# Five of eight sums of MLP weights moved into batch 0, and the rows of the next batch prepared one step sooner, in a cross-attention layer with a Strassen-like MLP

## The chip, the cores and the metric

One core of one Trainium2 chip runs the whole program. The metric is the device time of one execution in microseconds (us), as the median of several runs. The engines are TensorE (PE; its weight loads are PEld), VectorE (DVE), ScalarE (ACT), GpSimd (POOL) and SyncE (SP), which issues nearly all DMAs. Each engine works through its own queue in order and waits on semaphores. TensorE's clock has two levels, 1.2 and 2.4 GHz; the granted clock of the profile is the share of the higher one.

## The reference, cut to what matters

```
def forward(x, xf_1, xf_2, ...):
    x = x + cross_attention(layer_norm(x), xf_1, ...)
    x = x + cross_attention(layer_norm(x), xf_2, ...)
    h = layer_norm(x, ln_mlp_scale, ln_mlp_offset)      # x: 4 batches x 512 rows x 512
    h = gelu(h @ w_fc1 + b_fc1) @ w_fc2 + b_fc2         # w_fc1: 512 x 2048, w_fc2: 2048 x 512
    return x + h
```

Only the MLP (the last three lines) is touched. Its products are made in float32 quality from float16 halves: each operand is split into a high half and a low half, and three float16 products stand for one.

## The kernel before, in words

Attention of both layers runs first, tile by tile (16 tiles of 128 rows). From about 584 us on the MLP runs, batch by batch (512 rows each).

**Batch 0** is plain. For each block f of 128 hidden units (16 of them) PE makes `fc1(f)` (12 matmuls of 512 columns), then `fc2(f-1)` (12 more). Between the two, block f passes along a chain: ACT applies gelu, POOL makes the float16 high half (`gh`, L635), DVE makes the low half (`g_lo`, L1244), and only then PE may start `fc2(f)`. The order on PE is fc1(f), fc2(f-1), fc1(f+1), fc2(f), so the chain of f has the time of fc2(f-1) and fc1(f+1). Meanwhile ACT and DVE split the weights of later blocks (`w_hi` L728, `w_lo` L1083), and POOL, DVE and ACT prepare the rows of batch 1: statistics and normalising (`rows_step` on DVE, `rstd_mlp` and `affine_mlp` on POOL), four differences of row quarters (`terms` on DVE), their halves (`terms_hi` on ACT, `terms_lo` on POOL), and a transposing DMA (`turn_terms` on SP).

**Batches 1 to 3** use a Strassen-like scheme with seven products in place of eight: `fc1_pair(b, i)` makes two blocks of hidden units (i and i+8) from seven quarter-size products (6 matmuls of 256 columns each), between which the quarters of fc2 of the blocks before are set. There are eight pairs in a batch. DVE combines the products by adds that read the accumulators (L1022), ACT applies gelu to each half, POOL and DVE split it as before. The scheme needs, for each pair i, four sums of weight quarters. They are made once, for batch 1, and kept for batches 2 and 3:

- `load_raw(i)` on SP reads the weights of pair i again into `w_raw` (part of `ls`);
- `weight_sums(i)` on POOL makes four sums or differences (L553 to L559) into `w_sum`;
- `sums_hi(i)` on ACT (L713) and `sums_lo(i)` on DVE (L1018) split them into float16 halves in buffer `sum_halves(i)`.

There is one `w_raw` and one `w_sum`: the load of sum i+1 waits for POOL's sum i, and POOL's sum i+1 waits for `sums_lo(i)`. Before the change, sum 0 is made in two pieces at POOL steps 5 and 11 of batch 0 and split at step 12; sum 1 is begun at POOL steps 14 and 15 and split in pair 0 of batch 1; sums 2 to 7 are made at the POOL steps of pairs 0 to 5, and each sum i+1 is split in pair i, that is just ahead of the pair that uses it.

In `fc1_pair` PE waits for the sum of its pair ahead of the second product:

```
if b == 1:
    pe.wait_ge(s_slo, i + 1)
```

The rows of batch b+1 are prepared during batch b at steps that a number f = 0 to 15 sets: two steps to a pair, one for each half. On DVE `rows_step(b, 2 * i)` stands ahead of the adds that make the first gelu's input, and `rows_step(b, 2 * i + 1)` at the end of the pair. ACT's `terms_hi` stands between the two gelus of pairs 3 and 6. PE starts a batch only when both transposing DMAs of its rows (`turn_terms(b, 0)` and `turn_terms(b, 1)`) have landed.

Of the kernel before, what the change touches and what calls it, by code (L numbers as in the profile page):

```python
# [7 lines left out]
ALU = mybir.AluOpType  # L8
# [47 lines left out]
def program(nc, x_d, ctx_d, w_d, vec_d, rows_d, w12_d, y_d):  # L56
    with ExitStack() as ctx:
# [258 lines left out]
        def _(sp):  # L316
# [90 lines left out]
            for l in range(LAYERS):  # L407
# [62 lines left out]
                else:  # L470
                    sp.wait_ge(s_L, 2 * (base + T))
                    for n in range(WPARTS):
# [4 lines left out]
                        src = w12_d[:, FC * BLK + n * WB * BLK:FC * BLK + (n + 1) * WB * BLK]  # L477
                        sp.dma_start(mblk[:, at:at + WB, :].rearrange("p k n -> p (k n)"), src).then_inc(s_w2[n], 16)
            load_raw(0)
            turn_terms(1, 0)  # L480
            load_raw(1)
            turn_terms(1, 1)
            load_raw(2)
            load_raw(3)
            store_rows(0)
            load_raw(4)
            load_raw(5)
            turn_terms(2, 0)
# [11 lines left out]
        def _(pool):  # L500
# [42 lines left out]
                    g.tensor_tensor(xe[:, 1, 2 * BLK:NE * P], xt[:, 2 * BLK + HB:4 * BLK], xe[:, 0, 2 * BLK:NE * P],  # L543
                                    ALU.subtract).then_inc(s_elo, 1)

            def weight_sums(i, first):
                a11, a12 = w_raw[:, 0, 0:HB], w_raw[:, 0, HB:2 * HB]
                a21, a22 = w_raw[:, 1, 0:HB], w_raw[:, 1, HB:2 * HB]
                if first:
                    pool.wait_ge(s_raw, 32 * (i + 1))  # L550
                    if i:
                        pool.wait_ge(s_slo, i)
                    g.tensor_tensor(w_sum[:, 0], a21, a22, ALU.add).then_inc(s_wchain, 1)  # L553
                    g.tensor_tensor(w_sum[:, 2], a11, a21, ALU.subtract)
                else:
                    pool.wait_ge(s_wchain, 2 * i + 1)
                    g.tensor_tensor(w_sum[:, 1], w_sum[:, 0], a11, ALU.subtract).then_inc(s_wchain, 1)
                    pool.wait_ge(s_wchain, 2 * i + 2)
                    g.tensor_tensor(w_sum[:, 3], a12, w_sum[:, 1], ALU.subtract).then_inc(s_wsum, 1)  # L559
# [69 lines left out]
            for n in range(B * FC):  # L629
                b, f = divmod(n, FC)  # L630
                k = TPB * (b + 1)
                pool.wait_ge(s_gelu, n + 1)
                if n >= 2:
                    pool.wait_ge(s_fc2, n - 1)
                g.tensor_scalar(gh[:, n % 2, 0], g32[:, n % 2], up[:, UP_G:UP_G + 1], 1.0,  # L635
                                ALU.mult, ALU.mult).then_inc(s_ghi, 1)
                if b + 1 < B:
                    if f in (1, 2):
                        rstd_mlp(k + f - 1)
                    if f in (7, 8):  # L640
                        rstd_mlp(k + f - 5)
                    if f in (3, 4):
                        affine_mlp(k + f - 3)
                    if f in (9, 10):
                        affine_mlp(k + f - 7)
                    if f in (6, 12):
                        terms_lo(2 * b + f // 12, True)
                    if f in (7, 13):
                        terms_lo(2 * b + f // 13, False)
                if n in (5, 11):  # L650
                    weight_sums(0, n == 5)
                if n in (14, 15):
                    weight_sums(1, n == 14)
                if b == 1 and f % 2 == 0 and f // 2 + 2 < NF:
                    weight_sums(f // 2 + 2, True)
                    weight_sums(f // 2 + 2, False)
                if f >= 12:
                    add_crow_mlp(TPB * b + f - 12)

        @block.scalar  # L660
        def _(act):
# [136 lines left out]
            for n in range(FC):  # L798
# [13 lines left out]
                        w_hi(k)  # L812
                if n in (6, 12):
                    terms_hi(n // 12)
                if n == 12:
                    sums_hi(0)
            for b in range(1, B):
                for i in range(NF):
                    k = NF * (b - 1) + i
                    n = FC * b + 2 * i  # L820
                    act.wait_ge(s_prod, PRODUCTS * k + 1)
                    if k:
                        act.wait_ge(s_comb, SUMS * (k - 1) + 3)
                    a.activation(p1, kvp[0][:, 0:HB], ACT.Copy).then_inc(s_p1, 1)
                    act.wait_ge(s_comb, SUMS * k + 4)
                    gelu(g32[:, 0], g32[:, 0], i).then_inc(s_gelu, 1)
                    if b + 1 < B and i in (3, 6):
                        terms_hi(2 * b + i // 6)
                    if b == 1 and i + 1 < NF:
                        sums_hi(i + 1)  # L830
                    act.wait_ge(s_comb, SUMS * k + 7)
                    gelu(g32[:, 1], g32[:, 1], NF + i).then_inc(s_gelu, 1)

        @block.vector
        def _(dve):
# [421 lines left out]
            for f in range(FC):  # L1257
# [7 lines left out]
                for k in late_blocks(f):  # L1265
                    w_lo(k)
                rows_step(0, f)
                if f == 12:
                    sums_lo(0)
            dve.wait_ge(s_xlo, ATT)  # L1270
            for b in range(1, B):
                for i in range(NF):
# [17 lines left out]
                    dve.wait_ge(s_g, n)  # L1290
                    add(g32[:, 1, HB:2 * HB], acc[1][:, 0:HB], t5, SUMS * k + 5)
                    add(u2, acc[1][:, 0:HB], u2, SUMS * k + 6)
                    g_lo(n)
                    if i == 0:
                        tile_y(b - 1, 0)
                    dve.wait_ge(s_prod, PRODUCTS * k + 7)
                    add(g32[:, 1, 0:HB], acc[1][:, 0:HB], u2, SUMS * k + 7)
                    if b == 1 and i + 1 < NF:
                        sums_lo(i + 1)
                    if i == 0:  # L1300
                        for q in range(1, TPB):
                            tile_y(b - 1, q)
# [316 lines left out]
```

## Time and profile before

| | |
|---|---|
| median of 3 runs | 938.07 us (936.57 to 940.96) |
| the profiled execution | 940.05 us |
| its span in the profile | 938.2 us |
| mean granted clock of TensorE | 0.995 |
| PE busy | 903.9 us (96%) |
| DVE busy | 687.2 us (73%) |
| ACT busy | 406.9 us (43%) |
| POOL busy | 414.6 us (44%) |

The span runs from the first to the last instruction; the 1.85 us between it and the time of the profiled execution lie around the program. A busy PE is one that has a matmul in flight, at whichever of its two clocks, so a stage can lose time both by idle stretches and by matmuls that take longer.

### The profile page before, as it was taken

To read this page: it belongs to the slowest core of one execution; us is meant where nothing else is said; L and a number is where in the kernel's file an instruction comes from. 1 tells how busy PE (TensorE), PEld (TensorE's weight loads), DVE (VectorE), ACT (ScalarE), POOL (GpSimd) and SP (SyncE) were. 2 spreads that over 40 slices of the span, in tenths; PEclk is the share of its full clock that TensorE was granted. 3 is DMA by queue.
4 is the path that set the end of the run, shared out by engine and by line. 5 is a ranking of instruction groups with operands and counts; after the bars stand their busy time and mean duration, and the time that the engine had idled before them with its cause. 6 is when DMAs were issued, how large, how long until landed. Compare 5 with 4: busy or idle time off the path is not lost.

```text
span 938.2 us, 13391 instructions
## 1 busy us (share of the span) xinstructions
PE 903.9 (96%) x4617; PEld 521.9 (56%) x4617; DVE 687.2 (73%) x1201; ACT 406.9 (43%) x1044; POOL 414.6 (44%) x432
## 2 busy tenths in 40 slices
PE   8999999999999999999999999999987899998998
PEld 6788534444445888734444444444454556665664
DVE  4998888887766898888888877578476657665445
ACT  1384475555553276277555556444222222221211
POOL 0581115464531770113556763265665654552113
PEclk9999999999999999999999999999999999999999
DMA  9835423456876516312344668502221221203001
GB/s 325 319 127 187 104 65 90 80 88 133 184 173 175 203 64 208 88 19 46 72 96 96 132 140 205 175 1 63 62 91 39 69 40 45 40 15 72 1 1 45
DMA packets 159048, 97.98 MB, mean 104 GB/s; under 512 B 129922, under 2 KB 130562, under 8 KB 157956
## 3 DMA queue, kind: packets, MB, share of 16 engines
q1 hardware_dynamic: 158404, 96.50, 39.6%
q8 instruction: 37, 0.61, 0.3%
q10 hardware_dynamic: 576, 0.62, 0.2%
q14 instruction: 31, 0.25, 0.1%
HBM read 61.18 MB, written 4.19 MB: 70 GB/s over the span
## 4 chain that ended last, share of the span: by engine, by line
PE 68%; issue 9%; DVE 8%; POOL 7%; DMA 3%; ACT 3%; SPq 1%; DVEq 0%; POOLq 0%
PE pair L1404 14%; PE acc L1426 14%; PE pair L1508 12%; PE kvp L1338 9%; PE pair L1360 5%; PE kvp L1448 4%; PE kvp L1440 4%; PE acc L1448 3%; POOL x L564 2%; DVE mx L855 1%; DVE qk_bias L870 1%; ACT ls L743 1%; PE acc L1350 1%; POOL qk_bias L635 1%; DMA ls<-ctxT_dram 1%
## 5 line engine op out<-in xcount | busy, mean ns | idle before, releaser
L1508 PE MATMUL pair<-mreg,qk_bias 128*128 128x512 f16 x768 | 190.9, 384 | 2.0 <-DVE qk_bias L1244 2.0
L1404 PE MATMUL pair<-mreg,hT 128*128 128x512 f16 x768 | 171.6, 379 | 2.7 <-DMA hT<-xs 2.7
L1404 PEld LDWEIGHTS pair<-mreg,hT 128*128 128x128 f16 x768 | 74.6, 98 | 96.6 <-issue 4.4
L743 ACT ACTIVATE ls<-ls,ntop 128x64 f32<-128x64 f32 x512 | 125.7, 339 | 0.0
L717 ACT ACTIVATE qk_bias<-qk_bias,vec,dn_f 128x512 f32<-128x512 f32 x48 | 39.1, 815 | 187.4 <-DVE qk_bias L1022 187.4
L1426 PE MATMUL acc<-vreg,pt_hi 128*128 128x512 f16 x512 | 115.7, 379 | 0.8 <-DMA pt_hi<-ph 0.8
L1508 PEld LDWEIGHTS pair<-mreg,qk_bias 128*128 128x128 f16 x768 | 75.6, 99 | 70.3 <-DVE qk_bias L1244 3.3
L635 POOL TENSOR_SCALAR qk_bias<-qk_bias,up 128x512 f16<-128x512 f32 x64 | 46.7, 730 | 139.8 <-ACT qk_bias L717 139.2
L574 POOL TENSOR_TENSOR ls<-ls,tot 128x1024 f32<-128x1024 f32 x32 | 61.2, 1914 | 74.6 <-DVE tot L1065 74.6
L1244 DVE SCALAR_TENSOR_TENSOR qk_bias<-qk_bias,up 128x512 f16<-128x512 f32 x64 | 64.0, 1000 | 39.8 <-POOL qk_bias L635 38.7
L1426 PEld LDWEIGHTS acc<-vreg,pt_hi 128*128 128x128 f16 x512 | 50.0, 98 | 61.4 <-DMA pt_hi<-ph 1.5
L750 ACT ACTIVATE ph<-ls 128x1024 f16<-128x1024 f32 x32 | 33.9, 1059 | 111.7 <-POOL ls L574 111.7
L518 POOL TENSOR_TENSOR xs<-xh,xs 128x512 f16<-128x512 f32 x32 | 37.3, 1166 | 87.0 <-ACT xs L694 87.0
L564 POOL TENSOR_TENSOR x<-x,crow 128x512 f32<-128x512 f32 x32 | 42.7, 1346 | 67.3 <-DVE xh L969 67.3
L1338 PE MATMUL kvp<-ls,mreg 128*128 128x256 f32 x256 | 59.9, 394 | 4.7 <-DMA ls<-ctxT_dram 4.7
L1360 PE MATMUL pair<-mreg,vreg 128*128 128x256 f32 x256 | 61.2, 381 | 2.6 <-DVE mreg L901 2.5
L1045 DVE SCALAR_TENSOR_TENSOR ls<-pair,dn_l,qk_bias 128x512 f32<-128x512 f32 x64 | 45.0, 715 | 22.2 <-PE pair L1404 22.0
L1426 PE MATMUL acc<-vreg,pt_lo 128*128 128x512 f16 x256 | 60.5, 379 | 0.0
L1448 PE MATMUL kvp<-mreg,vreg 128*128 128x256 f16 x396 | 52.9, 273 | 6.8 <-DVE vreg L1018 4.2
L901 DVE SCALAR_TENSOR_TENSOR mreg<-pair,msc,mreg 128x256 f16<-128x256 f32 x128 | 53.7, 474 | 6.2 <-ACT mreg L684 5.9
L684 ACT ACTIVATE mreg<-pair,msc 128x256 f16<-128x256 f32 x128 | 50.3, 477 | 16.7 <-PE pair L1360 13.6
L1338 PEld LDWEIGHTS kvp<-ls,mreg 128*128 128x128 f32 x256 | 50.0, 198 | 12.8 <-issue 4.5
(173 smaller groups left out, 1517.6 us busy)
## 6 DMA issues: line engine op xcount, KB each, us to landing
vreg<-weights_dram SPq DMA_DIRECT2D x48, 512.0 KB, 5.7
ls<-w_dram SPq DMA_DIRECT2D x48, 256.0 KB, 2.9
mreg<-weights_dram SPq DMA_DIRECT2D x15, 512.0 KB, 5.6
x<-x_dram SPq DMA_DIRECT2D x4, 1024.0 KB, 5.8
vreg<-w_dram SPq DMA_DIRECT2D x4, 1024.0 KB, 5.5
mreg<-w_dram SPq DMA_DIRECT2D x4, 1024.0 KB, 7.5
y_dram<-x SPq DMA_DIRECT2D x16, 256.0 KB, 2.1
qk_bias<-rows_dram SPq DMA_DIRECT2D x2, 256.0 KB, 6.4
```

Source lines behind the costliest of these rows:

```text
L564: g.tensor_tensor(x[:, n % T, :], x[:, n % T, :], crow[:], ALU.add).then_inc(s_xc, 1)
L574: g.tensor_tensor(v, v, tot[:, n % 2, :].unsqueeze(2).to_broadcast([P, H, S]), ALU.mult).then_inc(s_prob, 1)
L635: g.tensor_scalar(gh[:, n % 2, 0], g32[:, n % 2], up[:, UP_G:UP_G + 1], 1.0, ALU.mult, ALU.mult).then_inc(s_ghi, 1)
L743: last = a.activation(ls[:, slot, at], ls[:, slot, at], ACT.Exp, bias=ntop[:, slot, h:h + 1])
L901: last = v.scalar_tensor_tensor(m16[:, h, :, c, 1, :], pairs[h % 2][:, c * BS:(c + 1) * BS].rearrange("p (b s) -> p b s", b=B), msc[:, h / ...
L1244: v.scalar_tensor_tensor(gh[:, slot, 1], g32[:, slot], up[:, UP_G:UP_G + 1], gh[:, slot, 0], ALU.mult, ALU.subtract).then_inc(s_g, 1)
L1338: last = t_.matmul(kvp[j % 2][:, hh * BS:(hh + 1) * BS], w[:, c * P:(c + 1) * P], cT[:, c, :], start=(c == 0), stop=(c == C - 1))
L1360: last = t_.matmul(pairs[h % 2][:, c * BS:(c + 1) * BS], wqv_at(h)[:, c * P:(c + 1) * P], k_at(h), start=True, stop=True)
L1404: last = t_.matmul(pairs[slot][:, grp * BLK:(grp + 1) * BLK], hT[:, slot, half * C + c, :], m16[:, grp * GH:(grp + 1) * GH, b, c, mhalf, : ...
L1426: last = t_.matmul(acc[slot][:], pt_lo[:, j, :] if half else pt_hi[:, slot, j, :], v16[:, b, j, vhalf], start=(j == 0 and half + vhalf == ...
L1448: last = t_.matmul(bank[:, 0:HB], weights[:, whalf, c * P:(c + 1) * P], rows[:, :, half * NE + term + c, :], start=(c == 0 and whalf + hal ...
L1508: last = t_.matmul(pairs[q // 2][:, (q % 2) * BLK:(q % 2 + 1) * BLK], gh[:, n % 2, half, q * P:(q + 1) * P], w[:, whalf], start=(r == 0 an ...
```

## The change

The five sums 0 to 4 are made in batch 0, at POOL steps 2, 5, 8, 11 and 14, and split at ACT and DVE steps 3, 6, 9, 12 and 15. Sums 5, 6 and 7 are made at POOL steps 17, 20 and 23 (in pairs 0, 2 and 3 of batch 1) and split in pairs 1, 3 and 4. Their loads move ahead in SP's queue, past the transposing DMAs. The rows of the next batch are prepared one step sooner in batches 1 and 2 (`row_step`), DVE's share of them in the first half of a pair stands behind the adds, and ACT's `terms_hi` stands behind the second gelu of pairs 2 and 5.

```
+SUM_STEPS = (2, 5, 8, 11, 14, 17, 20, 23)
+SUMS_AHEAD = 5
+SUM_PAIRS = (1, 3, 4)
...
+        def row_step(b, f):
+            return f + 1 if b else f
...
             load_raw(0)
+            load_raw(1)
+            load_raw(2)
             turn_terms(1, 0)
-            load_raw(1)
+            load_raw(3)
+            load_raw(4)
             turn_terms(1, 1)
-            load_raw(2)
-            load_raw(3)
+            load_raw(5)
             store_rows(0)
-            load_raw(4)
-            load_raw(5)
-            turn_terms(2, 0)
             load_raw(6)
             load_raw(7)
+            turn_terms(2, 0)
             turn_terms(2, 1)
...
+                e = row_step(b, f)
                 if b + 1 < B:
-                    if f in (1, 2):
-                        rstd_mlp(k + f - 1)
...
+                    if e in (1, 2):
+                        rstd_mlp(k + e - 1)
...
-                if n in (5, 11):
-                    weight_sums(0, n == 5)
-                if n in (14, 15):
-                    weight_sums(1, n == 14)
-                if b == 1 and f % 2 == 0 and f // 2 + 2 < NF:
-                    weight_sums(f // 2 + 2, True)
-                    weight_sums(f // 2 + 2, False)
+                if n in SUM_STEPS:
+                    weight_sums(SUM_STEPS.index(n))
...
-                if n == 12:
-                    sums_hi(0)
+                if n % 3 == 0 and n:
+                    sums_hi(n // 3 - 1)
...
                     gelu(g32[:, 0], g32[:, 0], i).then_inc(s_gelu, 1)
-                    if b + 1 < B and i in (3, 6):
-                        terms_hi(2 * b + i // 6)
-                    if b == 1 and i + 1 < NF:
-                        sums_hi(i + 1)
+                    if b == 1 and i in SUM_PAIRS:
+                        sums_hi(SUMS_AHEAD + SUM_PAIRS.index(i))
                     act.wait_ge(s_comb, SUMS * k + 7)
                     gelu(g32[:, 1], g32[:, 1], NF + i).then_inc(s_gelu, 1)
+                    if b + 1 < B and i in (2, 5):
+                        terms_hi(2 * b + i // 5)
...
-                if f == 12:
-                    sums_lo(0)
+                if f % 3 == 0 and f:
+                    sums_lo(f // 3 - 1)
...
                     if i or b > 1:
                         g_lo(n - 1)
-                    if b + 1 < B:
-                        rows_step(b, 2 * i)
...
                     add(u2, acc[1][:, 0:HB], u2, SUMS * k + 6)
+                    if b + 1 < B:
+                        rows_step(b, 2 * i)
                     g_lo(n)
...
-                    if b == 1 and i + 1 < NF:
-                        sums_lo(i + 1)
+                    if b == 1 and i in SUM_PAIRS:
+                        sums_lo(SUMS_AHEAD + SUM_PAIRS.index(i))
```

POOL's queue at steps 2 and 3 of batch 0, before: the last two rows of step 2 are the `rstd_mlp` (ve_m, rstd_m), then come `gh` of step 3 and its `affine_mlp`.

```order
L522 TENSOR_SCALAR ve_m<-mv_m 128x1
L524 TENSOR_TENSOR rstd_m<-ve_m,neg_half 128x1
L635 TENSOR_SCALAR qk_bias<-qk_bias,up 128x512
L529 TENSOR_TENSOR vreg<-vreg 128x512
L531 TENSOR_TENSOR vreg<-vreg 128x512
```

The same place of POOL's queue now (line numbers are those of the changed kernel):

```order
L528 TENSOR_SCALAR ve_m<-mv_m 128x1
L530 TENSOR_TENSOR rstd_m<-ve_m,neg_half 128x1
L558 TENSOR_TENSOR ls<-ls 128x256
L559 TENSOR_TENSOR ls<-ls 128x256
L561 TENSOR_TENSOR ls<-ls 128x256
L563 TENSOR_TENSOR ls<-ls 128x256
L639 TENSOR_SCALAR qk_bias<-qk_bias,up 128x512
L535 TENSOR_TENSOR vreg<-vreg 128x512
L537 TENSOR_TENSOR vreg<-vreg 128x512
```

The four operations of sum 0 stand between the `rstd_mlp` of step 2 and the `gh` of step 3. At step 8 the four of sum 2 stand between `rstd_mlp` and the `gh` of step 9 in the same way.

DVE's queue from step 9 to step 10 of batch 0, before: `g_lo`, two `w_lo`, the normalising of one tile, then `g_lo` of step 10.

```order
L1244 SCALAR_TENSOR_TENSOR qk_bias<-qk_bias,up 128x512
L1083 SCALAR_TENSOR_TENSOR vreg<-vreg,up 128x512
L1083 SCALAR_TENSOR_TENSOR mreg<-mreg,up 128x512
L987 TENSOR_SCALAR vreg<-x,mv_m,rstd_m 128x512
L1244 SCALAR_TENSOR_TENSOR qk_bias<-qk_bias,up 128x512
```

The same place of DVE's queue now:

```order
L1245 SCALAR_TENSOR_TENSOR qk_bias<-qk_bias,up 128x512
L1084 SCALAR_TENSOR_TENSOR vreg<-vreg,up 128x512
L1084 SCALAR_TENSOR_TENSOR mreg<-mreg,up 128x512
L987 TENSOR_SCALAR vreg<-x,mv_m,rstd_m 128x512
L1019 SCALAR_TENSOR_TENSOR hT<-ls,up,hT 128x1024
L1245 SCALAR_TENSOR_TENSOR qk_bias<-qk_bias,up 128x512
```

`sums_lo` of sum 2 (into `hT`) has come between the normalising and the next `g_lo`; the order at steps 3 and 4 is the same, with sum 0.

DVE's queue in pair 0 of batch 1, now: the last add that reads the accumulators ahead of `g_lo`, then the statistics of one tile of the next batch, then `g_lo`.

```order
L1023 SCALAR_TENSOR_TENSOR qk_bias<-acc1,xh 128x256
L1023 SCALAR_TENSOR_TENSOR xh<-acc1,xh 128x256
L974 BN_STATS stats_m<-x 128x6
L976 BN_AGGR mv_m<-stats_m 128x2
L1245 SCALAR_TENSOR_TENSOR qk_bias<-qk_bias,up 128x512
```

Before, `g_lo` followed the adds at once here, and the statistics stood at the end of the pair, behind the `sums_lo` of sum 1 and the output rows of batch 0.

## Rows read from the trace of the kernel before

**Rows 1.** Windows by batch: batches 0, 1 and 2 of the MLP.

```profile
core 0: us, PE busy (x) PEld busy (x) DVE busy (x) ACT busy (x) POOL busy (x), PEclk, DMA share, GB/s
584.30:670.60 86.30, 85.45 (x396) 38.59 (x395) 55.45 (x70) 36.21 (x52) 46.60 (x49) 1.00 0.30 82
670.60:767.60 97.00, 81.15 (x517) 50.46 (x516) 62.23 (x103) 25.18 (x35) 58.20 (x66) 0.96 0.24 63
767.60:848.90 81.30, 78.49 (x529) 51.41 (x527) 49.47 (x96) 20.27 (x29) 40.74 (x44) 1.00 0.18 37
```

**Rows 2.** Waits of PE in the MLP: waiter, releaser, total us, times, longest.

```profile
PE acc L1448 <- DVE xh L1022: 5.0, 6, 2.5
PE kvp L1448 <- DVE qk_bias L1018: 4.2, 2, 2.3
PE kvp L1448 <- DVE vreg L1018: 4.2, 2, 2.3
PE pair L1508 <- DVE qk_bias L1244: 2.0, 3, 0.8
```

**Rows 3.** Timeline of PE: start, length, instruction, idle time before it and releaser.

```profile
678.99 0.82 PE L1448 MATMUL kvp<-mreg,vreg 128*128 128x256 f16 x6
...
727.34 1.46 PE L1448 MATMUL acc<-mreg,vreg 128*128 128x256 f16 x6 [2.47 <-DVE xh L1022]
...
777.39 0.82 PE L1448 MATMUL kvp<-mreg,vreg 128*128 128x256 f16 x6
...
787.16 0.82 PE L1448 MATMUL kvp<-mreg,vreg 128*128 128x256 f16 x6
```

**Rows 4.** Timelines of POOL, ACT and DVE: the parts of one weight sum.

```profile
693.21 0.72 POOL L553 TENSOR_TENSOR ls<-ls 128x256 f32<-128x256 f32 x1 [1.67 <-DVE hT L1018]
...
680.09 1.28 DVE L1018 SCALAR_TENSOR_TENSOR pt_hi<-ls,up,pt_hi 128x1024 f16<-128x1024 f32 x1
...
700.22 1.14 ACT L713 ACTIVATE qk_bias<-ls,up 128x1024 f16<-128x1024 f32 x1
```

**Rows 5.** Timelines of POOL and DVE at steps 2 and 3 of batch 0.

```profile
607.73 1.27 POOL L529 TENSOR_TENSOR vreg<-vreg 128x512 f32<-128x512 f32 x1
609.07 1.59 POOL L531 TENSOR_TENSOR vreg<-vreg 128x512 f32<-128x512 f32 x1
...
602.70 0.75 DVE L1244 SCALAR_TENSOR_TENSOR qk_bias<-qk_bias,up 128x512 f16<-128x512 f32 x1 [1.81 <-POOL qk_bias L635]
...
607.86 1.68 DVE L1244 SCALAR_TENSOR_TENSOR qk_bias<-qk_bias,up 128x512 f16<-128x512 f32 x1 [1.81 <-POOL qk_bias L635]
609.47 1.75 DVE L1083 SCALAR_TENSOR_TENSOR vreg<-vreg,up 128x512 f16<-128x512 f32 x1
```

**Rows 6.** Batch 0: POOL and DVE at steps 3 and 9, and PE's fc2 of those steps.

```profile
606.42 0.55 POOL L524 TENSOR_TENSOR rstd_m<-ve_m,neg_half 128x1 f32<-128x1 f32 x1
607.07 0.69 POOL L635 TENSOR_SCALAR qk_bias<-qk_bias,up 128x512 f16<-128x512 f32 x1
...
638.91 1.67 DVE L1244 SCALAR_TENSOR_TENSOR qk_bias<-qk_bias,up 128x512 f16<-128x512 f32 x1 [1.81 <-POOL qk_bias L635]
...
610.18 2.59 PE pair L1508 x12
...
641.26 2.59 PE pair L1508 x12
```

**Rows 7.** Windows of 3.5 us behind two idle stretches of PE, and one of batch 0 (columns as in Rows 1).

```profile
727.30:730.80 3.50, 3.46 (x12) 1.75 (x13) 2.61 (x4) 1.77 (x2) 1.83 (x3) 0.55 1.12 225
...
848.90:852.40 3.50, 3.46 (x17) 2.01 (x18) 0.42 (x1) 0.39 (x1) 0.77 (x1) 0.64 0.00 0
...
600.00:605.18 5.18, 5.18 (x26) 2.35 (x24) 3.33 (x8) 2.00 (x4) 1.44 (x3) 1.00 0.00 0
```

**Rows 8.** Timelines at the end of batch 2: POOL's last row terms, PE's first product of batch 3.

```profile
840.07 1.65 POOL L543 TENSOR_TENSOR vreg<-vreg 128x768 f16<-128x768 f32 x1
...
848.94 0.83 PE L1448 MATMUL kvp<-mreg,vreg 128*128 128x256 f16 x6 [2.61 <-DMA mreg<-vreg]
```

More of the change, by code:

```diff
@@ L544, in terms_lo, with weight_sums @@
                                     ALU.subtract).then_inc(s_elo, 1)
-            def weight_sums(i, first):
+            def weight_sums(i):
                 a11, a12 = w_raw[:, 0, 0:HB], w_raw[:, 0, HB:2 * HB]
                 a21, a22 = w_raw[:, 1, 0:HB], w_raw[:, 1, HB:2 * HB]
[L549 to L559, printed above, removed]
+                pool.wait_ge(s_raw, 32 * (i + 1))
+                if i:
+                    pool.wait_ge(s_slo, i)
+                g.tensor_tensor(w_sum[:, 0], a21, a22, ALU.add).then_inc(s_wchain, 1)
+                g.tensor_tensor(w_sum[:, 2], a11, a21, ALU.subtract)
+                pool.wait_ge(s_wchain, 2 * i + 1)
+                g.tensor_tensor(w_sum[:, 1], w_sum[:, 0], a11, ALU.subtract).then_inc(s_wchain, 1)
+                pool.wait_ge(s_wchain, 2 * i + 2)
+                g.tensor_tensor(w_sum[:, 3], a12, w_sum[:, 1], ALU.subtract).then_inc(s_wsum, 1)
             def add_crow(n):
@@ L636, in _ @@
                                 ALU.mult, ALU.mult).then_inc(s_ghi, 1)
+                e = row_step(b, f)
                 if b + 1 < B:
-                    if f in (1, 2):
-                        rstd_mlp(k + f - 1)
[L640 to L649, printed above, removed]
-                if n in (5, 11):
-                    weight_sums(0, n == 5)
-                if n in (14, 15):
-                    weight_sums(1, n == 14)
-                if b == 1 and f % 2 == 0 and f // 2 + 2 < NF:
-                    weight_sums(f // 2 + 2, True)
-                    weight_sums(f // 2 + 2, False)
+                    if e in (1, 2):
+                        rstd_mlp(k + e - 1)
+                    if e in (7, 8):
+                        rstd_mlp(k + e - 5)
+                    if e in (3, 4):
+                        affine_mlp(k + e - 3)
+                    if e in (9, 10):
+                        affine_mlp(k + e - 7)
+                    if e in (6, 12):
+                        terms_lo(2 * b + e // 12, True)
+                    if e in (7, 13):
+                        terms_lo(2 * b + e // 13, False)
+                if n in SUM_STEPS:
+                    weight_sums(SUM_STEPS.index(n))
                 if f >= 12:
@@ L991, in rows_step @@
                 k = TPB * (b + 1)
+                e = row_step(b, f)
                 for r, at in enumerate((1, 2, 7, 8)):
-                    if f == at + 1:
+                    if e == at + 1:
                         norm_mlp(k + r)
                 for r, at in enumerate((1, 2, 7, 8)):
-                    if f == at:
+                    if e == at:
                         stats_mlp(k + r)
-                p = 2 * b + f // 11
+                p = 2 * b + e // 11
+                if e in (5, 11):
+                    terms(p, True)
                 if f in (5, 11):
-                    terms(p, True)
-                if f - (1 if b else 0) in (5, 11):
                     terms(p, False)
```

## The prediction, made before the changed kernel ran

> **What bounds the kernel now.** I read the windows by batch first, since the change touches only the MLP. In batch 0 PE is busy for 85.45 of 86.30 us, at a granted clock of 1.00; in batch 1 for 81.15 of 97.00 us, at 0.96; in batch 2 for 78.49 of 81.30 us [rows 1]. So batch 0 is bound by PE, and batch 1 is where PE waits. The list of PE's waits says on whom: on the adds of DVE (L1022), 5.0 us in 6 times, and on `sums_lo` (L1018), 4.2 and 4.2 us in the two groups with two waits each [rows 2]. Both are one cause, DVE's queue with the weight sums in it. Next the timeline of PE gives the undisturbed pair: two pairs of batch 2 begin at 777.39 and 787.16, so a pair takes 9.77 us when nothing is late [rows 3]. The first pair of batch 1 has one fc2 less (2.59 us [rows 6]), so batch 1 without a wait is 8 x 9.77 - 2.59 = 75.6 us. It takes 97.0: 21.4 us are lost there. Last comes the clock: behind the longest wait (2.47 us, at 727.34 [rows 3]) the next 3.5 us run at a granted clock of 0.55 [rows 7], that is mostly at the lower of its two levels; such a stretch loses 3.5 x 0.45 = 1.6 us. Behind the wait of 2.61 us ahead of batch 3 [rows 8] it is 0.64, a loss of 1.3 us [rows 7].
>
> **Batch 1, what goes.** One sum is four POOL operations of 0.72 us, 2.9 together, then 1.14 us on ACT and 1.28 us on DVE [rows 4]: 5.3 us in a row, and each sum begins only when DVE has split the one before, so the chain of sums went through every pair. Five of eight chains leave batch 1; the three that stay are due two pairs after they are made. I take every wait on L1018 as gone. Three things keep some loss. Pair 0 takes 8.4 us now (670.6 [rows 1] to 678.99 [rows 3]) against 9.77 - 2.59 = 7.2, and no sum is in it: 1.2 us stay. Pair 1 has DVE's queue full: statistics (0.9), four output rows, one normalising and `g_lo` stand ahead of its first add, which I put at 1.1 us late for its fifth product. In the six other pairs POOL's sum or ACT's `terms_hi` comes within a few tenths of what PE needs; 0.1 us each, 0.6. So 21.4 - 2.9 = 18.5 us go. The ends: 21.4 if none of the three costs anything, and 21.4 - 1.2 - 8 x 1.1 = 11.4 if every pair is as pair 1.
>
> **Batch 2, what goes.** It takes 81.3 us against 8 x 9.77 = 78.2: 3.1 us, of which 2.61 is PE's wait for the transposing DMA of the last row terms [rows 8]. POOL ends those terms at 840.07 + 1.65 = 841.7 and PE gets them at 848.9, 7.2 us later. One step sooner is half a pair, 4.9 us, so they land at 844.0, where PE wants them at 848.94 - 2.61 = 846.3. The wait goes, and the low clock after it: 3.1 + 1.3 = 4.4 us. Cover left is 2.3 us; if it were gone the 4.4 would come back.
>
> **Batch 0, what comes.** Three sums more are made here, and all five at other places. First the rule of meeting. A `g_lo` alone takes 0.75 us. The one that begins at 607.86, under POOL's operation of 607.73 to 609.00, takes 1.68 and ends at 609.54, and POOL's next operation takes 1.59 in place of 1.27; the following `w_lo` takes 1.75 and ends 0.56 behind POOL [rows 5]. So with both operands in SBUF they take turns: DVE ends some 0.54 us after POOL does, and POOL waits for DVE in turn. The Trainium skill says so too and more strictly (SBUF — State Buffer, "SBUF: two separate sides"): the pair of ports is an exclusive lock for the whole instruction, and the loser fully blocks. By that a met DVE operation would end its full 0.75 after POOL, 0.21 more than the row shows; at the twelve POOL operations that are new here the sum would be 2.5 us higher, 930.9 us. The row decides.
>
> Now the walk, from step to step, with these durations. Each fc2 is due 5.18 us (two times 2.59) after the one before.
> - Step 3: POOL ends step 2 at 606.42 + 0.55 = 606.97 and began `gh` of step 3 at 607.07 [rows 6]. Four operations of a sum now stand between: `gh` moves 2.9 us back, and `g_lo`, which meets POOL's next operation as before, from 609.54 [rows 5] to 612.4. fc2(3) was due at 610.18 [rows 6]: 0.64 us were spare, 2.2 us are lost.
> - Step 4: two `w_lo` (which take turns with POOL), the normalising and now `sums_lo` (1.28) stand ahead of `g_lo`, which ends at 618.45; fc2(4) is due at 612.4 + 5.2 = 617.6. 0.9 us are lost.
> - Steps 5 to 8: the sum of step 5 takes turns with DVE's row terms, which so end 1.5 us later against PE; ACT makes `terms_hi`, then `sums_hi` (1.14), and gelu 7 starts 1.2 us late. `g_lo` of step 7 is just in time, that of step 8 is 1.0 us late.
> - Step 9: as step 3. `g_lo` ended at 640.58 and fc2(9) was due at 641.26 [rows 6]: 0.68 spare, less 2.9, is 2.2 late. The delays before have brought PE 1.4 us nearer to DVE's statistics: 3.6 us are lost.
> - Step 10 is as step 4: 0.9.
> - Step 13: fc2(13) already waits 0.8 us [rows 2]. With the whole sum of step 11 in place of its second half, terms, ACT and POOL come 1.7 us later: 2.5 in place of 0.8.
>
> Together 2.2 + 0.9 + 1.0 + 3.6 + 0.9 + 1.7 = 10.3 us. Two of these waits, 3.6 and 2.5 us, are as long as those behind which the clock fell; at 1.45 each (the mean of 1.6 and 1.3) that is 2.9 more. So batch 0 gets 13.2 us longer. The ends: 2.2 + 2.2 = 4.4 us, if only steps 3 and 9 lose, by the spare time that the rows show; and, with POOL's and ACT's part of each of the five sums whole on the path, 5 x (2.9 + 1.14) = 20.2 us.
>
> Costed at nothing: the load of sum 0, since the DMA engines move nothing between 600.00 and 605.18 [rows 7] and POOL reads it at 607.0; the loads moved ahead of the transposing DMAs in SP's queue, whose conditions (POOL steps 2 to 11) come before those of the transposes; the shifted `terms_hi`, which ends about when PE needs the copy queued behind it (0.1 us a pair, counted above).
>
> **Sum.** + 13.2 - 18.5 - 4.4 = -9.7 us. The profiled execution took 940.05 us (span 938.2), so it would take 930.4; it stands 2.0 above the median of the runs, 938.07, against which I give the number: **928.4 us**.
>
> **Rivals.**
> - *Batch 0 hides more.* Only steps 3 and 9 lose (4.4 us) and no clock falls: 938.07 + 4.4 - 18.5 - 4.4 = 919.6. For it: POOL is busy for only 46.6 of 86.3 us there and DVE for 55.45 [rows 1]. Against: the lost time comes from order, not from load, and steps 4, 8 and 10 follow from the same rows.
> - *DVE stays the bound of batch 1.* Every pair is as pair 1: 11.4 us go there, not 18.5: 935.5 us, within 0.5% of before. For it: most of PE's waits in batch 1 fall on the adds, not on `sums_lo` itself. Against: the same adds, with rows but no sums, keep up in batch 2.
> - *Batch 0 pays more than it gives; slower.* The path gelu, `gh`, `g_lo` carries all five sums whole, with DVE's split: 5 x (2.9 + 1.14 + 1.28) = 26.6 us, and the clock falls behind each, 5 x 1.45 = 7.3: + 33.9 - 22.9 gives 949. It decides as soon as batch 0 gets over 22.9 us longer. For it: two sums already lose 2.2 and 3.6 us each by the walk. Against: sums 1, 3 and 4 stand at steps where POOL waits for ACT afterwards, and each wait of PE gives the other engines time.
>
> **How the numbers follow.** The measurement can tell about 0.5%, 4.7 us, from no change. The forecast's own range is 922 to 933; its chance is 0.50. The first rival has 0.25, the second 0.15, the third 0.10. The range 916 to 938 takes in the forecast, nearly all of the first rival (916.7 with the whole 21.4 gone in batch 1) and most of the second, and leaves out the third and some of the tails. Faster: 0.48 of the forecast, 0.25, and 0.03 of the second rival, 0.76. Within 0.5%: 0.02 + 0.12 + 0.01 = 0.15. Slower: 0.09.
>
> **What would show it.** Right: in batch 0 new waits of PE for `g_lo` ahead of fc2(3) and fc2(9), the second the longest, and batch 0 about 99 us long; in batch 1 no wait on `sums_lo`, its length about 78 us; no wait for the DMA ahead of batch 3. A batch 0 under 92 us speaks for the first rival, a batch 1 over 83 us for the second, a batch 0 over 109 us for the third. The prediction is wrong if batch 1 keeps waits on `sums_lo`, or if new waits of PE stand anywhere but at these steps.

## The result, and the profile after

| | before | changed |
|---|---|---|
| median | 938.04 us (936.57 to 940.96, 4 runs) | 926.87 us (925.41 to 928.49, 4 runs) |
| ratio, 95% interval | | 0.9878 [0.9849, 0.9906] |
| span of the profiled execution | 938.2 us | 926.7 us |
| batch 0 / 1 / 2, window | 86.3 / 97.0 / 81.3 us [rows 1] | 96.8 / 79.8 / 78.2 us |

The changed kernel is 1.2% faster, 11.2 us; 928.4 was forecast, within 916 to 938. Between the two spans 11.5 us went: batch 0 took 10.5 more, batch 1 gave 17.2 and batch 2 gave 3.1, and what stands behind batch 2 gave the last 1.7.

The windows of the changed kernel by batch, in the columns of [rows 1]:

```profile
584.30:681.10 96.80, 87.90 (x397) 38.66 (x396) 61.77 (x73) 40.46 (x56) 61.50 (x62) 0.98 0.34 96
681.10:760.90 79.80, 76.80 (x517) 49.77 (x516) 62.40 (x100) 21.59 (x31) 50.93 (x53) 1.00 0.20 51
760.90:839.10 78.20, 78.20 (x530) 51.68 (x529) 52.71 (x96) 19.12 (x29) 39.02 (x42) 1.00 0.17 38
```

PE's idle time has changed places. Batch 0, which PE filled before, now leaves it idle for 96.80 - 87.90 = 8.9 us. In batch 1 it is idle for 3.0 us in place of 15.9, and batch 2 has none. The list of PE's waits (waiter, releaser, total us, times, longest) answers to [rows 2]:

```profile
PE pair L1509 <- DVE qk_bias L1245: 9.5, 6, 3.6
PE kvp L1449 <- ACT xs L824: 1.2, 1, 1.2
PE acc L1449 <- DVE xh L1023: 1.0, 1, 1.0
PE pair L1509 <- DVE x L1255: 0.4, 2, 0.2
PE kvp L1449 <- DVE xh L1023: 0.2, 1, 0.2
```

No wait on `sums_lo` is left (10.5 us in 6 times before: the 4.2 and 4.2 of [rows 2], and 1.6 and 0.5 in two single waits), the adds have 1.2 us in place of 5.0, and none is on a DMA. New are the waits for `g_lo` (L1245): 9.5 us in 6 times, where there were 2.0 in 3. Five of them, 8.9 us, are in batch 0. The timeline of PE there shows each in front of its fc2:

```profile
612.53 4.40 PE L1509 MATMUL pair<-mreg,qk_bias 128*128 128x512 f16 x12 [2.26 <-DVE qk_bias L1245]
...
640.47 2.76 PE L1509 MATMUL pair<-mreg,qk_bias 128*128 128x512 f16 x12 [0.18 <-DVE qk_bias L1245]
...
649.41 2.76 PE L1509 MATMUL pair<-mreg,qk_bias 128*128 128x512 f16 x12 [3.59 <-DVE qk_bias L1245]
...
655.51 2.76 PE L1509 MATMUL pair<-mreg,qk_bias 128*128 128x512 f16 x12 [0.75 <-DVE qk_bias L1245]
...
673.35 2.76 PE L1509 MATMUL pair<-mreg,qk_bias 128*128 128x512 f16 x12 [2.12 <-DVE qk_bias L1245]
```

They are fc2(3), (8), (9), (10) and (13). A wait costs 0.16 us more than it says: 12 matmuls take 2.75 us to their last end, but the next 12 begin 2.59 us after the first. And fc2(3) itself takes 4.40 us, with the clock down. So 8.9 + 5 x 0.16 + 1.65 is 11.35 us; less the one wait that was there before (0.8 + 0.16) it is 10.4, the batch's whole excess.

Why fc2(3) waits is read on POOL and then on DVE at step 3 ([rows 5, 6] before):

```profile
606.49 0.55 POOL L530 TENSOR_TENSOR rstd_m<-ve_m,neg_half 128x1 f32<-128x1 f32 x1
607.01 0.72 POOL L558 TENSOR_TENSOR ls<-ls 128x256 f32<-128x256 f32 x1
...
609.18 0.73 POOL L563 TENSOR_TENSOR ls<-ls 128x256 f32<-128x256 f32 x1
610.00 0.69 POOL L639 TENSOR_SCALAR qk_bias<-qk_bias,up 128x512 f16<-128x512 f32 x1
610.66 1.27 POOL L535 TENSOR_TENSOR vreg<-vreg 128x512 f32<-128x512 f32 x1
```

```profile
610.80 1.67 DVE L1245 SCALAR_TENSOR_TENSOR qk_bias<-qk_bias,up 128x512 f16<-128x512 f32 x1 [4.67 <-POOL qk_bias L639]
```

The four operations of sum 0 take 607.01 to 609.91, `gh` follows at 610.00, and `g_lo`, which meets POOL's next operation, ends at 612.47; PE starts 0.06 us later. The prediction put the end of `g_lo` at 612.4.

Stage lengths let all kernels be compared, since the start of the MLP shifts by up to 3.1 us between executions. The table takes each stage from its first product: of batch 0 the first fc1, of batches 1 to 3 the first product that reads a weight sum (584.20, 681.78, 761.60 and 839.72 in the changed kernel).

| kernel | batch 0 | batch 1 | batch 2 |
|---|---|---|---|
| before | 87.15 | 97.01 | 81.33 |
| changed | 97.58 | 79.82 | 78.12 |
| changed, again | 97.76 | 79.78 | 78.12 |
| rows moved alone | 87.13 | 93.65 | 78.13 |
| sums moved alone | 97.55 | 84.08 | 81.62 |
| sums 0 and 2 ahead of `rstd_mlp` | 95.07 | 79.79 | 78.12 |
| ACT's copy ahead of `terms_hi` | 97.55 | 78.41 | 78.12 |
| `gh` of batch 0 on ACT | 86.25 | 79.67 | 78.12 |
| `gh` on ACT in all batches, copy first | 86.25 | 77.83 | 78.12 |
| before, `gh` of batch 0 on ACT | 86.13 | 95.34 | 81.66 |

Where one kernel repeats, a stage agrees within 0.2 us. Batch 1 of the kernel before does not: it is the same program in the last row, and 1.7 us shorter there.

### The profile page after: what moved, and what is told of

It is laid out like the page before. It is cut to its first block, busy times and chain, and to the rows that moved or that the text cites. A ratio compares the mean times of both kernels' runs of the same rounds, so it can differ in the third digit from the quotient of the medians.

```text
span 926.7 us, 13394 instructions
## 1 busy us (share of the span) xinstructions
PE 899.9 (97%) x4617; PEld 520.2 (56%) x4617; DVE 697.0 (75%) x1201; ACT 407.5 (44%) x1044; POOL 421.6 (45%) x432
## 4 chain that ended last, share of the span: by engine, by line
PE 71%; DVE 10%; issue 8%; POOL 5%; DMA 4%; ACT 2%; SPq 0%; DVEq 0%; ACTq 0%; POOLq 0%
PE pair L1509 14%; PE acc L1427 14%; PE pair L1405 14%; PE kvp L1339 7%; PE kvp L1449 6%; PE pair L1361 5%; PE acc L1449 5%; PE kvp L1441 2%; POOL x L568 2%; DMA ls<-w_dram 2%; DVE mx L855 1%; DVE qk_bias L1245 1%; ACT ls L743 1%; PE acc L1351 1%; DMA ls<-ctxT_dram 1%
## 5 line engine op out<-in xcount | busy, mean ns | idle before, releaser
L1509 PEld LDWEIGHTS pair<-mreg,qk_bias 128*128 128x128 f16 x768 | 74.7, 98 | 78.7 <-DVE qk_bias L1245 12.9
L1245 DVE SCALAR_TENSOR_TENSOR qk_bias<-qk_bias,up 128x512 f16<-128x512 f32 x64 | 71.7, 1121 | 31.5 <-POOL qk_bias L639 30.2
L750 ACT ACTIVATE ph<-ls 128x1024 f16<-128x1024 f32 x32 | 33.9, 1059 | 111.6 <-POOL ls L578 111.6
L1339 PE MATMUL kvp<-ls,vreg 128*128 128x256 f32 x256 | 55.6, 379 | 0.0
```

Source lines behind the costliest of these rows:

```text
L1245: v.scalar_tensor_tensor(gh[:, slot, 1], g32[:, slot], up[:, UP_G:UP_G + 1], gh[:, slot, 0], ALU.mult, ALU.subtract).then_inc(s_g, 1)
L1339: last = t_.matmul(kvp[j % 2][:, hh * BS:(hh + 1) * BS], w[:, c * P:(c + 1) * P], cT[:, c, :], start=(c == 0), stop=(c == C - 1))
L1509: last = t_.matmul(pairs[q // 2][:, (q % 2) * BLK:(q % 2 + 1) * BLK], gh[:, n % 2, half, q * P:(q + 1) * P], w[:, whalf], start=(r == 0 an ...
```

## The experiments

Theory A is the prediction's account: in batch 1 the chain of sums made the loss, in batch 0 the four POOL operations ahead of `gh` make it. The expectations name the rivals. Each run has its own median of the kernel before, measured beside it (936.3 to 937.5 us).

**Rows moved alone.** Before, with the change's part for the rows; against the changed kernel:

```
-                if n in SUM_STEPS:
-                    weight_sums(SUM_STEPS.index(n))
+                if n in (5, 11):
+                    weight_sums(0, n == 5)
+                if n in (14, 15):
+                    weight_sums(1, n == 14)
+                if b == 1 and f % 2 == 0 and f // 2 + 2 < NF:
+                    weight_sums(f // 2 + 2, True)
+                    weight_sums(f // 2 + 2, False)
...
```

and so for the loads, `sums_hi` and `sums_lo`.

> Only the rows of the next batch are moved (one step sooner, behind the adds); the weight sums stand as before. Theory A, that the chain of sums made batch 1 long and the late rows only the end of batch 2: batch 0 stays at 86.3 us, batch 1 at 95 to 97, the waits on sums_lo stay, the wait for the transposing DMA ahead of batch 3 goes and batch 2 takes 78.2; about 4.8 us less than before, 933. Rival B, that DVE's order (rows ahead of the adds) made batch 1 long: batch 1 falls to 88 or less, the time to about 924.

Measured: 928.96 us against 936.32, 0.9925 [0.9910, 0.9939]. Batch 2 is at 78.13, as in the changed kernel, so its 3.1 us belong to the rows. But batch 1 is 3.4 us shorter too, with every sum where it was, and A had it at 95 to 97. (By the medians the run gains 7.4 us, of which batch 2 and what follows it give 4.8; that leaves 2.6.) Its waits of PE still stand on `sums_lo` (here L1023), 10.2 us of them in place of 10.5:

```profile
PE kvp L1453 <- DVE vreg L1023: 4.6, 3, 2.1
PE kvp L1453 <- DVE pt_hi L1023: 2.4, 1, 2.4
PE kvp L1453 <- DVE hT L1023: 1.9, 1, 1.9
...
PE kvp L1453 <- DVE qk_bias L1023: 1.3, 2, 0.9
PE acc L1453 <- DVE xh L1027: 1.3, 2, 1.0
```

The waits on the adds fell from 5.0 us [rows 2] to 1.3: with the statistics and row differences behind the adds, the adds are in time. The next run tells what held them.

**Sums moved alone.** The changed kernel without the part for the rows:

```
         def row_step(b, f):
-            return f + 1 if b else f
+            return f
...
+                    if b + 1 < B:
+                        rows_step(b, 2 * i)
                     dve.wait_ge(s_prod, PRODUCTS * k + 4)
...
-                    if b + 1 < B:
-                        rows_step(b, 2 * i)
                     g_lo(n)
```

and `terms_hi` back between the gelus of pairs 3 and 6.

> Only the sums are moved; the rows stand as before. Theory A: batch 0 takes 96.8 us, as in the changed kernel, batch 1 78 to 81, batch 2 keeps its wait for the DMA (81.3), the first pair of batch 3 its low clock; 10.5 more and 17 less, about 931.5. Rival B: batch 1 stays at 90 or more, and the time is 941 or more.

Measured: 935.37 us, 0.9991 [0.9976, 1.0007]: no gain that the runs can tell. Batch 0 pays 10.4 us, and batch 1, at 84.08 above A's 78 to 81, gives 12.9, not 17.2. The waits of PE in the whole program name what is left:

```profile
PE pair L1508 <- DVE qk_bias L1244: 9.7, 6, 3.6
PE acc L1448 <- DVE xh L1022: 5.2, 5, 2.5
PE kvp L1448 <- DMA mreg<-vreg: 3.8, 2, 2.6
```

None stands on `sums_lo`, but the adds hold 5.2 us, 2.48 of them in one wait at 728.30. That is as much as before and at the same place of the program (5.0, 2.47 at 727.34 [rows 2, 3]). DVE's timeline ahead of it tells what it is:

```profile
718.58 2.29 DVE L1018 SCALAR_TENSOR_TENSOR vreg<-ls,up,vreg 128x1024 f16<-128x1024 f32 x1 [0.82 <-ACT vreg L713]
720.79 0.68 DVE L974 BATCH_NORM_STATS2 stats_m<-x 128x6 f32<-128x512 f32 x1
...
724.86 0.86 DVE L987 TENSOR_SCALAR vreg<-x,mv_m,rstd_m 128x512 f32<-128x512 f32 x1 [1.60 <-POOL vreg L549]
725.65 0.68 DVE L974 BATCH_NORM_STATS2 stats_m<-x 128x6 f32<-128x512 f32 x1
726.36 0.18 DVE L976 BATCH_NORM_AGGREGATE mv_m<-stats_m 128x2 f32<-128x6 f32 x1
726.46 0.40 DVE L1022 SCALAR_TENSOR_TENSOR qk_bias<-kvp,xs 128x256 f32<-128x256 f32 x1
```

The normalising of a next tile (L987) writes where POOL's row terms (L549) still read; DVE stands 1.60 us for POOL, and the four adds stand behind it. The kernel before has the same row, with 2.12 us. So the rows' work ahead of the adds makes this wait, which A did not name. But a weight sum feeds it: `sums_lo` of sum 6, split at the end of pair 3, holds DVE for 2.29 us ahead of the statistics (L974), POOL's `gh` that meets it takes 1.66 us in place of 0.69, and POOL's row terms come later for both. In batch 2, where the same rows stand ahead of the same adds and no sum is made, the wait at this place is a tenth:

```profile
809.76 0.83 PE L1448 MATMUL acc<-mreg,vreg 128*128 128x256 f16 x6 [0.24 <-DVE xh L1022]
```

So the wait takes both, rows ahead of the adds and a sum ahead of the rows; no run took that one sum away alone. In batch 1 the rows' part gives 3.4 us alone and 84.08 - 79.82 = 4.3 with the sums gone, of which 1.4 are a wait for the transposing DMA ahead of batch 2; the sums give 12.9 alone.

In batch 0, which is the changed kernel's, no low clock came behind fc2(3) here, and then fc2(4) and fc2(8) waited 0.74 and 0.72 us.

**Sums 0 and 2 ahead of `rstd_mlp`.** The changed kernel, in POOL's queue:

```
+                if n in (2, 8):
+                    weight_sums(SUM_STEPS.index(n))
                 e = row_step(b, f)
...
-                if n in SUM_STEPS:
+                if n in SUM_STEPS and n not in (2, 8):
```

> The changed kernel with sums 0 and 2 ahead of rstd_mlp in POOL steps 2 and 8, where POOL waits 3.5 us for DVE's statistics. Theory A, that batch 0 pays for the place of a sum (between rstd_mlp and the next gh, on the path of g_lo): PE's wait ahead of fc2(3) falls from 2.3 to under 1, that ahead of fc2(9) from 3.6 to under 1.8, batch 0 to 91 to 93 us, the time to about 922. Rival C, that batch 0 pays for the load which POOL and DVE take in turns: the statistics come later by what the sum takes, the waits stay or stand at other steps, and batch 0 stays at 95 to 98.

Measured: 923.06 us, 0.9863 [0.9846, 0.9880], which the time alone can't tell from the changed kernel. Batch 0 takes 95.07 us: only 2.5 us less, above A's 91 to 93 and in rival C's range. The waits ahead of fc2(3) and fc2(9) shrank from 2.26 to 1.14 and from 3.59 to 2.08, less than A had. The one ahead of fc2(8) is 1.10, where the changed batch 0 has 0.7 when no low clock comes behind fc2(3); none came here. The timelines of POOL and DVE say why so little:

```profile
600.31 1.18 POOL L559 TENSOR_TENSOR ls<-ls 128x256 f32<-128x256 f32 x1
601.45 1.17 POOL L561 TENSOR_TENSOR ls<-ls 128x256 f32<-128x256 f32 x1
602.70 1.05 POOL L563 TENSOR_TENSOR ls<-ls 128x256 f32<-128x256 f32 x1
604.96 0.19 POOL L528 TENSOR_SCALAR ve_m<-mv_m 128x1 f32<-128x1 f32 x1 [1.20 <-DVE mv_m L978]
```

```profile
600.83 1.21 DVE L1086 SCALAR_TENSOR_TENSOR vreg<-vreg,up 128x512 f16<-128x512 f32 x1
601.96 1.21 DVE L1086 SCALAR_TENSOR_TENSOR mreg<-mreg,up 128x512 f16<-128x512 f32 x1
```

In its new place the sum meets DVE's `w_lo`: an operation of 0.72 us takes up to 1.18, a `w_lo` takes 1.21 (0.74 where it meets nothing). DVE's statistics come later for it, and POOL, done with the sum, stands 1.20 us for them with the next `gh` queued behind. That is what C said. So this run does not decide for A; the one with `gh` on ACT does.

**ACT's copy ahead of `terms_hi`.** The changed kernel with one call moved:

```
                     a.activation(p1, kvp[0][:, 0:HB], ACT.Copy).then_inc(s_p1, 1)
+                    if b + 1 < B and i in (3, 6):
+                        terms_hi(2 * b + i // 6)
...
-                    if b + 1 < B and i in (2, 5):
-                        terms_hi(2 * b + i // 5)
```

> The changed kernel with ACT's terms_hi behind the copy of the first product in pairs 3 and 6, in place of behind the second gelu of pairs 2 and 5. Theory A: PE's wait of 1.2 us for that copy in pair 3 of batch 1 goes, nothing else changes, since the DMA ahead of batch 3 had 2 us to spare; about 925.6. Rival D: the row terms come later by 2 us and PE waits for the transposing DMA again ahead of batch 2 or 3; 926 to 929.

Measured: 924.30 us, 0.9874 [0.9857, 0.9892]. The time alone can't tell that from the changed kernel; the stage can: batch 1 is 1.4 us shorter, PE's wait of 1.20 us for `xs` is gone, and the transposing DMA is still in time. The term is shown.

**The changed kernel again**, beside the next two.

> The changed kernel once more, on the chip of the two runs beside it. Batch 0 (from the first fc1 to the first product with a sum) 97.6 us and batch 1 79.8, as before; the waits ahead of fc2(3), fc2(9) and fc2(13) again 2.3, 3.6 and about 2 us. If the fall of the clock hangs on the length of the wait, it comes behind fc2(3) as in its first profile; if not, it may stand behind another wait or none.

Measured: 926.24 us against 937.54, 0.9881 [0.9864, 0.9897]. Ahead of fc2(3) and fc2(9) its waits are those of the first execution (2.26 and 3.58); its low clocks are not (last section), and behind the second of them fc2(10) no longer waits.

**`gh` of batch 0 on ACT.** The changed kernel; POOL's `gh` keeps to batches 1 to 3:

```
+            def g_hi(n):
+                act.wait_ge(s_gelu, n + 1)
+                if n >= 2:
+                    act.wait_ge(s_fc2, n - 1)
+                a.activation(gh[:, n % 2, 0], g32[:, n % 2], ACT.Copy, scale=up[:, UP_G:UP_G + 1]).then_inc(s_ghi, 1)
...
                 gelu(g32[:, n % 2], kvp[n % 2][:], n).then_inc(s_gelu, 1)
+                g_hi(n)
```

> The changed kernel with gh of batch 0 (the float16 high half of a gelu block) made by ACT in place of POOL, so that no gelu block passes through POOL's queue. Theory A, that a block waits there behind a sum: the waits ahead of fc2(3), fc2(9) and fc2(13) fall to under 0.5 us each, batch 0 from 97.6 to 88 or 89 us (87.1 before the change), the time by 8 to 9 us to about 918. Theory C, that DVE's halves take turns with POOL's operations whatever the path: DVE's g_lo still ends late, batch 0 keeps half of the 10.4 us and more, 92 or above, the time falls by 5 at most.

Measured: 914.77 us, 0.9760 [0.9745, 0.9774], 11.5 us below the changed kernel measured beside it, and more than A expected. Batch 0 takes 86.25 us: all that the sums had cost there is gone, and the 0.8 us of before too. The windows of batch 0, of the changed kernel and of this one (columns as in [rows 1]):

```profile
584.20:681.78 97.58, 88.68 (x403) 39.34 (x402) 62.55 (x73) 40.56 (x56) 61.93 (x62) 0.98 0.34 96
```

```profile
581.39:667.64 86.25, 86.25 (x403) 39.25 (x402) 63.70 (x75) 52.23 (x72) 51.45 (x46) 1.00 0.37 107
```

PE has no idle time, while DVE is busy for 63.70 us in 75 operations, where the changed kernel has 62.55 in 73 and a longer window. So DVE and POOL take turns about as much as before, and it costs PE nothing. The timelines of ACT, DVE and PE at step 3, each in turn:

```profile
603.12 0.72 ACT L724 ACTIVATE qk_bias<-qk_bias,up 128x512 f16<-128x512 f32 x1
```

```profile
603.95 1.02 DVE L1253 SCALAR_TENSOR_TENSOR qk_bias<-qk_bias,up 128x512 f16<-128x512 f32 x1 [1.83 <-ACT qk_bias L724]
```

```profile
607.29 2.75 PE L1517 MATMUL pair<-mreg,qk_bias 128*128 128x512 f16 x12
```

`gh` follows gelu at once, `g_lo` ends at 604.97 though it meets sum 0, and fc2(3) needs it at 607.29. What batch 0 paid for was thus the place of `gh` in POOL's queue, not the turns that the sums take with DVE. (The edit also takes the work of `gh` itself off POOL, 61.93 to 51.45 us; no run separates the two.)

**Before, with `gh` of batch 0 on ACT.** The same edit in the kernel before.

> The kernel before the change, with gh of batch 0 made by ACT, as in the run that tried this on the changed kernel. Theory A, that only the sums behind which a gelu block waits in POOL's queue make batch 0 longer: with the sums where they were there is little to win, batch 0 goes from 87.1 to 86.2 us (its one wait, ahead of fc2(13)), batch 1 stays at 97.0, and the time falls by 1 us. Rival E, that gh on ACT is a gain by itself, whatever the sums: the time falls by 5 us and more.

Measured: 935.71 us against 936.34, 0.9997 [0.9984, 1.0010]. Batch 0 gains the 1.0 us that it had to gain. The edit is worth 1.2% only where sums stand in that queue.

Batch 1 was to stay at 97.0 us and took 95.34, with the same program. Here the clock fell behind a wait of 2.27 us at 715.39 (granted clock 0.55 in the 3.5 us behind it; 1.00 behind the same wait of the kernel before), PE came later to the adds of pair 4, and its wait for them was 0.74 us in place of 2.47 [rows 3]:

```profile
725.15 0.83 PE L1456 MATMUL acc<-mreg,vreg 128*128 128x256 f16 x6 [0.74 <-DVE xh L1030]
```

So batch 1 of the kernel before differs by 1.7 us between executions. Against this one the rows moved alone gain 1.7 us in batch 1, not 3.4.

**`gh` on ACT in all batches, and the copy first.** The two edits together, with `g_hi(n)` and `g_hi(n + 1)` behind the two gelus of each pair and no `gh` on POOL.

> As the run before, with gh on ACT in all four batches and terms_hi behind the copy of the first product. Theory A: batch 0 at 88 to 89 us, batch 1 at 78.4 or less, batches 2 and 3 unchanged at their 9.77 us a pair; 1.3 us less than the run before. Rival: ACT, with two gelus, two high halves, the copy and sums_hi in a pair, becomes late with the copy, and batches 1 to 3 get longer by 0.2 us a pair and more, 5 us in all.

> The fastest version once more, timed in five rounds: 0.971 to 0.976 of the kernel before; batch 0 86.2 us, batch 1 77.8, batch 2 78.1, and no fall of the clock in the MLP.

Measured: 912.67 us, 0.9735 [0.9718, 0.9751], and in a second set of runs 911.95 against 936.34, 0.9743 [0.9727, 0.9760]. It beats both kernels, by 2.6% and 1.5%. PE's waits in the MLP are down to these:

```profile
PE acc L1453 <- DVE xh L1027: 1.0, 1, 1.0
PE pair L1513 <- DVE x L1259: 0.4, 2, 0.2
```

## Why the prediction was right, and where it was not

It named the right signs, nearly all places, and the cause of batch 0, and its total was 1.5 us off. That nearness is in part luck: batch 0 came out 2.8 us better than its term, batch 1 1.3 us worse, the rest 0.4 us better. The terms, each wait with its 0.16:

| term | forecast | measured |
|---|---|---|
| step 3 | +2.2 | +2.4 |
| step 4 | +0.9 | 0 |
| steps 5 to 8 | +1.0 | +0.3 |
| step 9 | +3.6 | +3.75 |
| step 10 | +0.9 | +0.9 |
| step 13 | +1.7 | +1.3 |
| low clock in batch 0 | +2.9 | +1.7 |
| batch 1 | -18.5 | -17.2 |
| batch 2 and what follows it | -4.4 | -4.8 |
| sum | -9.7 | -11.5 (spans; the rows above add to 0.15 more) |

- **Batch 0.** "`g_lo` ... from 609.54 to 612.4" held to 0.1 us, and the waits ahead of fc2(9), (10) and (13) stood where the walk put them. It also held that the order of POOL's queue, not the load, was the cause: shown by `gh` on ACT, though not by the sums moved within the queue.
- **Steps 4 and 8** came out smaller for a reason that the walk left out. Behind the wait of step 3 fc2(3) ran at a low clock and ended 1.65 us later, so fc2(4) was due after `g_lo`, and the lag was smaller up to step 8. Where the clock stayed up, with the sums moved alone, the two waits were 0.74 and 0.72 us, 0.9 each with the 0.16: the 0.9 and 1.0 of the forecast. The changed kernel run again has it at the other step: behind its second fall, at fc2(9), the 0.75 us ahead of fc2(10) are gone. The clock fall and these waits stand in for one another; the prediction added them. Batch 0 takes 97.58 us with one fall behind fc2(3), 97.55 with one behind fc2(9) (the sums moved alone) and 97.76 with both. So the walk's 10.3 us are by themselves what batch 0 paid, 10.4, and the 2.9 us for the clock on top of them are the term that was wrong.
- **The clock.** "Two of these waits, 3.6 and 2.5 us": in the execution of the table the low clock came behind neither, but behind the 2.26 us of step 3, once; in others it came behind the 3.6 (last section). The price of one, 1.45 us, was 1.65.
- **Batch 1, its size.** The term mis-sized is "0.1 us each" in the six other pairs. Pair 3 kept 1.4 us, pair 4 0.35. Pairs 0 and 1 kept 1.2 and 1.1, as forecast: they begin at 681.13, 689.51 and 700.35, so take 8.4 and 10.84. The timeline of ACT in pair 3:

```profile
711.35 0.82 ACT L717 ACTIVATE qk_bias<-qk_bias,vec,dn_f 128x512 f32<-128x512 f32 x1 [3.43 <-DVE qk_bias L1023]
712.74 0.63 ACT L706 ACTIVATE vreg<-vreg 128x512 f16<-128x512 f32 x1 [0.58 <-DVE vreg L1015]
713.28 1.25 ACT L707 ACTIVATE vreg<-vreg 128x1280 f16<-128x1280 f32 x1
714.44 0.36 ACT L824 ACTIVATE xs<-kvp 128x256 f32<-128x256 f32 x1
```

  Of PE, the same pair:

```profile
714.86 0.83 PE L1449 MATMUL kvp<-mreg,vreg 128*128 128x256 f16 x6 [1.20 <-ACT xs L824]
```

  ACT has `terms_hi` (L706, L707) ahead of the copy that PE waits for, and itself waits for DVE's row differences, which meet POOL's sum 6 (708.67 to 712.43; DVE's L1011 and L1012 take 0.81 and 0.94 us there). The prediction costed this place at nothing but a tenth: "the shifted `terms_hi`, which ends about when PE needs the copy". It ended 1.2 us after. By the prediction's own words, "if new waits of PE stand anywhere but at these steps", this wait counts against it.
- **Batch 1, its cause.** "Both are one cause, DVE's queue with the weight sums in it" was right for the waits on `sums_lo` and half right for the adds, and only the experiments show it, since the total hides it. With the rows alone moved and every sum in its place, the adds' waits fall from 5.0 to 1.3 us; the rows' part is worth 1.7 to 4.3 us in batch 1, and the sums alone give 12.9. The objection to the second rival, that the adds keep up in batch 2 "with rows but no sums", is true (0.24 us); it left out that moving the rows and leaving the sums frees the adds as well.
- **Batch 2.** POOL ends the last row terms at 829.03 and batch 3 begins at 839.06, 10.0 us later, where 7.2 are needed: 2.8 us of cover, 2.3 by the forecast. The first 3.5 us of batch 3 run at the full clock.
- **The rivals.** Batch 0 hid no more than a little, and "pays more than it gives" missed by far: batch 0 paid 10.5, not 33.9. Batch 1, at 79.8, stayed under the 83 that would have spoken for the second; but the sums without the rows came out at no change, with batch 1 at 84.1.

`g_lo` at 610.80, under POOL's operation of 610.66 to 611.93, ends at 612.47, 0.54 us behind it, as before the change; the `g_lo` of [rows 5] that meets nothing takes 0.75. The Trainium skill (SBUF — State Buffer, "SBUF: two separate sides") has the blocked engine wait for the other's whole instruction. Were its own 0.75 us to follow whole, `g_lo` would end 0.21 us later than the trace has it.

## What to carry to other kernels

Before work is put into an engine's spare time, look at what is queued behind it there: batch 0 had room for every sum on POOL, and lost 10 us because one 0.7 us step of PE's chain stood behind them; on another engine that step cost nothing. Move the link of the chain out of the queue rather than the filler within it: sums 0 and 2 placed ahead won 2.5 us, `gh` on ACT 11.3. And a change of two parts wants each run alone: here one alone was worth nothing, the other 0.75%, the two together 1.2%.

## What the hardware showed that was not expected

**Equal waits, unequal clocks.** The windows of 3.5 us behind the waits ahead of fc2(3) and fc2(9), in the changed kernel (columns as in [rows 1]; the last three numbers are granted clock, DMA share and GB/s):

```profile
612.50:616.00 3.50, 3.47 (x11) 1.39 (x12) 3.50 (x4) 0.48 (x1) 2.42 (x3) 0.64 0.05 19
649.40:652.90 3.50, 3.49 (x17) 1.61 (x18) 3.50 (x4) 0.47 (x1) 2.42 (x3) 1.00 0.06 21
```

In the changed kernel run again:

```profile
610.20:613.70 3.50, 3.47 (x9) 1.29 (x10) 3.50 (x4) 0.48 (x1) 2.42 (x3) 0.52 0.05 20
647.10:650.60 3.50, 3.50 (x10) 1.36 (x11) 3.50 (x4) 0.44 (x1) 2.42 (x3) 0.58 0.05 19
```

And with the sums moved alone, whose batch 0 is the same:

```profile
609.80:613.30 3.50, 3.48 (x17) 1.60 (x18) 3.50 (x4) 0.47 (x1) 2.42 (x3) 1.00 0.05 18
646.50:650.00 3.50, 3.50 (x10) 1.29 (x11) 3.50 (x4) 0.42 (x1) 2.42 (x3) 0.58 0.04 16
```

PE waited 2.26 us ahead of the first and 3.6 ahead of the second in all three, and the clock went to its lower level for part of the window behind the first alone, behind both, and behind the second alone. So which of the two a fall follows is not a matter of their length, and each fall made an fc2 1.45 to 1.7 us longer (4.2 to 4.45 us in place of 2.76). Of these windows the slowed ones hold 9 to 11 matmuls, those at full clock 17. The Trainium skill (TensorE: Matmul & The Clock Gate, "Part 1: The HAM clock gate") says that the number of slowed matmuls differs from run to run of one kernel, and means those at its start; here, behind waits in mid-kernel, the fall itself comes and goes. In all twelve executions of the changed kernel and of the one with ACT's copy ahead, which has the same batch 0, the mean granted clock is 0.996 or 0.998; in all four with sums 0 and 2 placed ahead, where the longest wait is 2.11 us, it is 1.000. What else decides was not tried. For a forecast a fall is a chance and not a price; and in this batch, where PE waits again soon after, a second fall made the stage 0.2 us longer, not 1.7.

**Turns are cheap off the chain.** DVE and POOL met about as much in batch 0 of the kernel with `gh` on ACT (DVE busy 63.70 us in 86.25) as in the changed one (62.55 in 97.58), and PE was never idle there: an operation that takes 1.7 us in place of 0.75 costs only where something waits for it.
